# Bilinear field products of a recommender: matmuls of two groups in a row, then the sums of two

## The diff under test

From group 11 on, TensorE takes the matmuls of two groups (11 and 12, 13 and 14, ...) and then the sums of two (9 and 10, 11 and 12, ...). The products have four slots instead of three. GpSimd's products begin with group 37 instead of 34, and its additions ("merge") stand later in the order.

```diff
-PROD_SLOTS = 3
+PROD_SLOTS = 4
...
 LAG = 2
+
+TWO_FROM = 11
...
-POOL_FROM = 34
+POOL_FROM = 37
...
-    cross 8 1, cross 8 2, merge 1 0, ahead 3 3 3, cross 8 3, merge 1 1, cross 8 4, merge 1 2, ahead 4 0 4
-    cross 8 5, merge 1 3, cross 8 6, merge 2 0, ahead 4 1 4, turn 9, cross 8 7, merge 2 1, view 4 0, cross 9 0
-    merge 2 2, ahead 4 2 4, view 4 1, cross 9 1, merge 2 3, view 4 2, cross 9 2, ahead 4 3 4, view 4 3, cross 9 3
-    view 4 4, cross 9 4, ahead 5 0 5, view 4 5, cross 9 5, inner 4 0, ahead 5 1 5, inner 4 1, ahead 5 2 5
+    cross 8 1, cross 8 2, ahead 3 3 3, cross 8 3, cross 8 4, ahead 4 0 4, cross 8 5, merge 1 0, cross 8 6
+    merge 1 1, ahead 4 1 4, turn 9, cross 8 7, merge 1 2, view 4 0, cross 9 0, merge 1 3, ahead 4 2 4, view 4 1
+    cross 9 1, merge 2 0, view 4 2, cross 9 2, merge 2 1, ahead 4 3 4, view 4 3, cross 9 3, merge 2 2, view 4 4
+    cross 9 4, merge 2 3, ahead 5 0 5, view 4 5, cross 9 5, inner 4 0, ahead 5 1 5, inner 4 1, ahead 5 2 5
     cross 9 6, ahead 5 3 5, cross 9 7
...
                     m = group_number((what, *at))
                     bilinear(m)
                     unsummed.append(m)
-                    if len(unsummed) > LAG:
+                    while len(unsummed) > LAG and (m < TWO_FROM or (m - TWO_FROM) % 2 == 1 or m == last):
                         sum_group(unsummed.pop(0))
```

## The program it belongs to

```python
e = jnp.stack([tbl_0[ids[:, 0]], ..., tbl_39[ids[:, 39]]], axis=1)   # 512 x 40 x 32, float32
iidx, jidx = jnp.triu_indices(40, k=1)                               # 780 pairs of fields
z = jnp.einsum('bpd,pde,bpe->bp', e[:, iidx, :], bilinear_matrices, e[:, jidx, :])
h = jnp.concatenate([z, dense_ctx], axis=1)                          # 512 x 796
h = jnp.maximum(h @ W_top1 + b_top1, 0.0)                            # 512 x 512
h = jnp.maximum(h @ W_top2 + b_top2, 0.0)                            # 512 x 256
y = h @ W_top3
```

## Where the time went without the edit

| | |
|---|---|
| median of 3 runs | 183.12 us (182.63 to 183.59) |
| the profiled execution | 182.71 us, its span 180.9 us |
| PE busy | 169.9 us (94%) |
| DVE busy | 150.0 us (83%) |
| POOL busy | 125.6 us (69%) |
| ACT busy | 84.7 us (47%) |
| granted clock of TensorE, mean | 0.981 |

### One profiled run, no edit

The page is one execution under the profiler, slowest core; times in us unless marked ns, Lnnn a source line. Parts: engine busy times, 40 slices in busy tenths (PEclk is TensorE's granted clock), DMA queues, the critical chain, the costliest instruction groups (busy, mean ns, idle before and its releaser), DMA issues.

```text
span 180.9 us, 3666 instructions
## 1 busy us (share of the span) xinstructions
PE 169.9 (94%) x1481; PEld 51.1 (28%) x1481; DVE 150.0 (83%) x202; ACT 84.7 (47%) x129; POOL 125.6 (69%) x126
## 2 busy tenths in 40 slices
PE   7695999979999999999999999999999999998994
PEld 2242455422221222222222222222222222222461
DVE  1784799969999999999999999998889888988310
ACT  4439769652783487333433674333225453221211
POOL 4777777777777777777777777777999995532000
PEclk9879699999999999999999999999999999999999
DMA  5899999501001100011010000101000000000000
GB/s 150 249 404 411 410 405 406 181 15 20 11 12 17 16 11 14 11 18 14 11 18 11 15 16 13 15 15 15 4 0 4 0 2 4 0 0 0 4 0 0
DMA packets 8376, 13.21 MB, mean 73 GB/s; under 512 B 2572, under 2 KB 6032, under 8 KB 7976
## 3 DMA queue, kind: packets, MB, share of 16 engines
q1 hardware_dynamic: 5136, 11.29, 16.7%
q0 software_dynamic: 3072, 1.58, 5.3%
q10 hardware_dynamic: 152, 0.11, 0.2%
HBM read 12.97 MB, written 0.00 MB: 72 GB/s over the span
## 4 chain that ended last, share of the span: by engine, by line
POOL 53%; PE 27%; issue 16%; DMA 1%; ACT 1%
POOL gathered L462 52%; PE z_ps L743 9%; PE y_ps L731 8%; PE y_ps L764 4%; PE y_ps L787 2%; PE y_ps L823 2%; PE y_ps L819 2%; DMA ids_cols_sb<-in_ids_cols 1%; POOL prod L469 1%; PE y_ps L780 1%; ACT z_sb L535 0%; ACT prod L575 0%; PE z_ps L831 0%; POOL rows_sb L458 0%; ACT dense_sb L577 0%
## 5 line engine op out<-in xcount | busy, mean ns | idle before, releaser
L462 POOL DMA_INDIRECT gathered<-in_table,rows_sb x96 | 94.6, 985 | 29.2 <-issue 28.9
L617 DVE TENSOR_TENSOR prod<-y_ps,emb_t 128x1024 f32<-128x1024 f32 (+1 forms) x107 | 91.2, 895 | 8.9 <-PE y_ps L731 8.9
L731 PE MATMUL y_ps<-emb_t,m_sb 32*128 32x512 f32 x400 | 57.0, 639 | 2.6 <-DVE prod L617 1.8
L743 PE MATMUL z_ps<-prod,sel_z_sb 128*32 128x512 f32 x400 | 53.1, 604 | 0.2 <-POOL prod L469 0.2
L531 ACT COPY y_copy<-y_ps 128x512 f32<-128x512 f32 x50 | 29.3, 586 | 47.2 <-PE y_ps L731 46.4
L689 PE MATMUL y_ps<-onehot,scratch 128*32 128x512 bf16 x374 | 26.7, 420 | 3.7 <-DVE onehot L597 3.7
L597 DVE TENSOR_SCALAR onehot<-scratch,row_of_sb 128x2048 bf16<-128x2048 int16 (+1 forms) x36 | 24.6, 741 | 5.1 <-ACT scratch L495 2.3
L731 PEld LDWEIGHTS y_ps<-emb_t,m_sb 32*128 32x128 f32 x400 | 15.9, 182 | 44.4 <-issue 22.3
L469 POOL TENSOR_TENSOR prod<-y_copy,emb_t 128x512 f32<-128x512 f32 x16 | 20.4, 1277 | 7.5 <-ACT y_copy L531 7.5
L764 PE MATMUL y_ps<-z_sb,w_sb 128*32 128x512 f32 x192 | 25.0, 592 | 0.0
L621 DVE TENSOR_TENSOR prod<-y_copy,emb_t 128x512 f32<-128x512 f32 x34 | 23.1, 678 | 0.0
(11 more groups left out here) (43 smaller groups left out, 59.8 us busy)
## 6 DMA issues: line engine op xcount, KB each, us to landing
prod<-in_ids_rows SPq DMA_DIRECT2D x3, 1024.0 KB, 11.0
m_sb<-in_m_in SPq DMA_DIRECT2D x6, 512.0 KB, 10.8
w_sb<-in_w SPq DMA_DIRECT2D x1, 1792.0 KB
gathered<-in_table,rows_sb POOLq DMA_INDIRECT x96, 2.4
scratch<-in_small SPq DMA_DIRECT2D x2, 640.0 KB, 8.2
scratch<-in_small SPq DMA_DIRECT2D x2, 512.0 KB, 6.4
w_sb<-in_w SPq DMA_DIRECT2D x1, 512.0 KB
m_sb<-in_m_in SPq DMA_DIRECT2D x1, 128.0 KB
```

The source lines that it names most:

```text
L462: pool.indirect_dma_start(out=gathered[:, g, u, :], out_offset=None, in_=table[:, :], in_offset=bass.IndirectOffsetOnAxis(ap=rows_sb[:, GA ...
L617: nc.vector.tensor_tensor(prod[:, m % PROD_SLOTS, t:t + n, :], y_ps[:, bank(m, t):bank(m, t) + n, :], emb, ALU.mult).then_inc(prod_ready, 1)
L731: mm = nc.tensor.matmul(y_ps[:, bank(m, t), :], m_sb[DIM * t:DIM * t + DIM, m, :], emb_t[DIM * t:DIM * t + DIM, x // CH, :], start=True, s ...
L743: mm = nc.tensor.matmul(z_ps[DIM * t:DIM * t + DIM, :], sel_z_sb[:, CH * (QZ - 1 - k):CH * (QZ - 1 - k) + DIM], prod[:, m % PROD_SLOTS, t, ...
```

## Expected

From group 11 on TensorE was taken as the bound, hardly waiting, with VectorE just behind. 183.1 + 13.5 (bank waits) + 4.5 (z waits) - 1 (idle absorbed) = 200 us, 8 in 10 between 194 and 204.

## On the chip

Change in run time: +9.1%.

The changed kernel takes 198.97 us (median of 10 runs, 197.97 to 200.59) against 182.37 us for the kernel before (median of 10 runs, 182.01 to 183.59): 1.0905 times as long, 95% interval 1.0868 to 1.0941. The profiled execution took 198.77 us, its span is 196.9 us.

What follows compares the result with a forecast made beforehand.

Steps and rivals of the forecast that it cites:

- A pair with its ahead block goes from 5.0 to 5.74 us: TensorE from group 11: second group waits for the first's tile 0 bank, +0.75 us a pair.
- 18 such pairs, +13.5 us: TensorE's paired groups: the bank wait recurs in 18 pairs, +13.5 us; group 47 to 48 is spared.
- its 1 us: TensorE and VectorE: about 1 us of idle time already there is absorbed, taken off the sum.
- Five waits for z, +4.5 us: Sums after groups 9, 17, 25, 33, 41: the second waits for ScalarE's copy, five times 0.9 us, +4.5 us.
- GpSimd's later start and the fourth slot lie on no path: GpSimd's products and the product slots: claimed to lie on no path, with no time in the sum.
- 183.1: Whole kernel before the change: the base time in us to which the forecast added its terms.
- What the change was to bring: TensorE's sums: two in a row take 1.85 us, saving 0.15 us a pair, as much for two groups if not held.
- its other side: Second group not held: TensorE loses 0.3 us a pair, VectorE's 2.4 us a group sets pace, 179.5 us; faster 0.05.

## Review

### Why the prediction was right, and where a term missed

The main cause: the second group of a pair needs a bank of `y_ps` that the first has just filled, and nothing stands between the two. Four tiles each make eight, and there are seven banks, so the second group's last tile falls on the bank of the first's tile 0, and TensorE stands still until VectorE has multiplied that tile. The bank is free 1.96 us after the first group's start, and the first group itself takes 1.07 us. With one sum at a time the same bank is needed, but a sum, or a sum and an ahead block, fills the gap. In the changed kernel this is 14.9 us of idle TensorE in 17 waits from 66 us on, and 1.19 us in the first pair. With this wait alone (17 pairs) the kernel took 192.16 us, against 180.11 us with one sum at a time and all else as changed: 12 us of the 18.9 us that the pairs cost. The kernel waits ahead of all four tiles of the second group, though only the last takes that bank; a wait ahead of that tile alone was not tried. The Trainium skill, "PSUM — Partial Sum Buffer", section "Specifications (TRN2)", gives 8 banks per partition. The kernel takes seven for `y_ps` and one for z; no run here shows more than these.

The second cause: the pairs lie so that a chunk of z ends with the first sum of a pair. The second sum writes the same bank and waits for ScalarE's copy of it, five times 0.7 us idle, 1.77 us from sum to sum instead of 0.88. With only this wait and the one in the first pair the kernel took 186.39 us, 6.3 us over the 180.11.

The pairs thus cost 18.9 us, and GpSimd's part of the change gains 2.3 us (182.37 to 180.11 us without pairs): 16.6 us in all.

Point by point:

- *A pair with its ahead block goes from 5.0 to 5.74 us.* Right: 5.74 us was measured in the changed kernel, 4.99 us with one ahead block between the two groups. Its parts held as well: 1.96 us from first to second group where 1.94 was forecast, 0.75 us from the start of the product to TensorE's where 0.73 was.
- *18 such pairs, +13.5 us.* Right in the mechanism, a little high. From group 11 to the end the kernel with 17 pairs and this wait alone was 11.6 us longer than with one sum at a time, 0.68 us a pair: a little of the wait was idle time there before, as the prediction allowed with its 1 us.
- *Five waits for z, +4.5 us.* Right in number and size; with the ahead blocks between the groups, so that these and the waits of the first two pairs were left, the same stretch was 5.9 us longer, of which five times 0.9 is 4.5. The first pair was taken as one like the others: its wait for the bank was 1.19 us, not 0.8.
- *GpSimd's later start and the fourth slot lie on no path.* Right of the changed kernel, where GpSimd waited 16.36 us for its first copy, but wrong as a term of the sum. The kernel before was held by GpSimd: its gathers end at 126.9 us (126.1 to 129.0 in the eight profiles), and the product of group 34 comes only then. With four slots alone the kernel took 182.19 us although its groups began 3.2 us earlier, and TensorE waited 2.68 us for that product; with GpSimd's products from group 37, its additions later and one sum at a time it took 180.11 us (180.56 with three slots). The base of the pairs' cost is thus 180.1 us, not 183.1; of these 3 us 0.7 is the scatter of the three executions that 183.1 came from (ten give 182.37), and 2.3 is what this term put at nothing. And the pairs cost 18.9 us, not 17: 17.8 of it from group 11 on, and about 1 us in the stage ahead of it, which varies by itself. The two misses cancel, 200 forecast and 198.97 measured; that the number came so close is luck. The mechanism of the waits was right, and from the right base the same terms give 197.1, still in the range. The chain of work that ended last in the kernel before had shown it, with GpSimd at 53% of the span, nearly all of it gathers; the 0.19 us of wait in its timeline looked like nothing because that execution was itself late by 3 us.
- *What the change was to bring.* Two sums in a row do take less, 1.74 us up to an ahead block in the changed kernel where two alternating ones take 0.88 and 1.00. The Trainium skill, "TensorEngine Tiling (Array Packing)", section "Key Properties", says that a change of tiling mode drains TensorE; the trace agrees: a sum followed by an ahead block of the same tile shape lasts 0.88 us, and one followed by a group of the other shape 1.00 us. But 0.12 us a change is small beside a wait of 0.8 us, and with the pairs moved one group later, so that an ahead block fills the wait for the bank and none for z is left (there was one wait of 0.64 us for ScalarE's copy, in the first pair), the kernel took 180.15 us against 180.11 with none: the ahead block between the groups costs the changes that the two sums save. What two groups in a row save with a bank to spare was not tried, so what the prediction set on its other side, the bank free in time and 0.3 us of TensorE gained a pair, stays unmeasured. It also read VectorE as 2.4 us a group; its 19.64 us for eight groups are 2.46, which would have left 0.1 us a pair and 181.5 us, not 179.5.

### What to carry to other kernels

Before work is taken in twos to save a change of mode, ask which buffer the second needs from the first, and how long after the first's start it is free: here 2 x 4 tiles met 7 banks, the bank was free after 1.96 us, the first group lasted 1.07, and the 0.14 us that two sums in a row save were paid with a wait of 0.8 us for another engine's first product. What stands between two steps (a sum, an ahead block) may be what hides their wait; where it can't be spared it can be moved, and a shift of the pairs by one group took the time from 199.0 to 180.2 us. And a short wait in one trace doesn't say that an engine has slack: where its own chain is as long as the other's, it holds every faster execution, which shows when a kernel that starts the stage earlier does not end earlier.

### What the runs showed of the hardware

GpSimd's 96 gathers kept nearly the same pace in every kernel here: most took 0.94 or 0.95 us with 0.30 us of issue before the next, 1.25 us from one to the next; some took 1.02 us or more, so that the mean was 1.29 us in the kernel before and in the changed one, where TensorE was busy 98% and 84% of the time beside them (80 to 100 us). They ended between 126.1 and 129.0 us.

The stage ahead of the groups varies by 3 us between executions of nearly the same instructions: group 11 began between 60.61 and 64.02 us. In the profile of the kernel before VectorE stood still 2.34 us, until 15.99 us, for ScalarE's cast of ids, and TensorE 2.14 us, until 16.89 us; from 18 to 20 us the granted clock was 0.50, the lower of its two levels (1.2 of 2.4 GHz), and 0.86 on average from 12 to 20 us. With four slots alone the same stretch had 1.00:

```profile
12.00:20.00 8.00, 5.86 (x92) 2.61 (x88) 5.22 (x8) 7.83 (x7) 6.24 (x6) 0.86 1.02 405
18.00:20.00 2.00, 2.00 (x24) 0.81 (x20) 1.56 (x3) 2.00 (x2) 1.45 (x2) 0.50 1.02 414
```

```profile
12.00:20.00 8.00, 7.41 (x140) 2.92 (x136) 7.56 (x12) 7.45 (x7) 6.12 (x6) 1.00 1.02 401
```

The first two are of the kernel before, the last of the one with four slots. The slots are not the cause: the kernel with three slots and GpSimd from group 37 had the full clock as well, and the one with the pairs one group later, with four slots, had 0.82. What goes with the late start is ScalarE's wait for the second small table to land. It was 5.2 us in the kernel before and 4.8 with the pairs one group later (group 11 at 63.82 and 64.02 us), 4.6 in the changed kernel (62.01), and 2.8 to 4.0 in the five others (60.61 to 61.72). Nothing was run to test that, and why the table lands late stays open.
